# Decoder layer: self-attention over heads moved from VectorE and GpSimd to TensorE with reordering through DRAM, and experts over sorted blocks of rows

## What was changed

Self-attention goes to TensorE. Query, key and value rows of a tile are stored to DRAM and read back in another order, so that a partition holds one head of eight tokens in groups (8 tokens x 16 heads = 128 rows); one matmul for each group of 8 tokens then gives 128 x 128 scores, of which the diagonal 16 x 16 pieces are wanted. The pieces are stored to DRAM and read back with tokens on partitions; the softmax is taken, the probabilities go through DRAM into a block-diagonal tile, and its product with the values goes through DRAM once more to become the usual rows. Rows after cross-attention are scattered to DRAM by expert, two copies of each, with counts kept by matmuls. When all tiles are through, the experts run over 39 blocks of 128 sorted rows, with weights picked by a register offset; outputs are scattered back by row number, and a last pass adds them with their weights and takes the last layer norm. The six-stage loop becomes 22 unrolled steps of seven stages, of which the experts are no longer a part.

```diff
-        def qk_factors(n):
-
-            q = qk[:, HD * PH * n:HD * PH * (n + 1)].rearrange("p (h d) -> p h d", d=HD)
-            k = qk[:, D:2 * D].rearrange("p (t d) -> p t d", d=HD)
-            return (qk_pr[:, PH * n:PH * n + PH], q.unsqueeze(2).to_broadcast([P, PH, H, HD]),
-                    k.unsqueeze(1).to_broadcast([P, PH, H, HD]))
-
-        def av_factors(n):
-
-            return (av_pr[:, PH * n:PH * n + PH],
-                    p_self[:, PH * n:PH * n + PH].unsqueeze(2).to_broadcast([P, PH, HD, H]),
-                    v_dt[:].unsqueeze(1).to_broadcast([P, PH, HD, H]))
-
-        block = es.enter_context(nc.Block())
...
+        d_qkv = dram("d_qkv", (3 * H, P, HD))
+        d_s = dram("d_s", (P, H, H))
+        d_p = dram("d_p", (P, H, H))
+        d_attn = dram("d_attn", (H, P, HD))
+        d_rows = dram("d_rows", (ZROW + P, RW))
+        d_y = dram("d_y", (TRASH + P, D))
...
 @block.sync
+            def step(j):
+                tP, tQ, tA, tB, tC, tD, tF = tiles(j)
+                if tA is not None:
+                    sp.wait_ge(p_stored, 16 * tA + 16)
+                    hold(sp, avs_done, tA)
+                    if tA == 0:
+                        sp.wait_ge(c_diag, 1)
+                    for t in range(T8):
+                        sp.dma_start(p_diag[t::T8, :, H * t:H * t + H],
+                                     d_p[NG * t:NG * t + NG].rearrange("g t h -> t g h")).then_inc(p_loaded, 16)
+                if tP is not None:
+                    sp.wait_ge(qk_out, tP + 1)
+                    sp.wait_ge(v_out, tP + 1)
+                    hold(sp, g_loaded, 16 * tP)
+                    sp.dma_start(d_qkv.rearrange("h n d -> n h d"), qkv).then_inc(qkv_stored, 16)
+                if tQ is not None:
+                    for m in range(2):
+                        sp.wait_ge(s_out[m], 2 * tQ + 2)
+                    hold(sp, s_loaded, 16 * tQ)
+                    for t in range(T8):
+                        sp.dma_start(d_s[NG * t:NG * t + NG].rearrange("g h t -> h g t"),
+                                     s_all[t::T8, :, H * t:H * t + H]).then_inc(s_stored, 16)
+                if tP is not None:
+                    sp.wait_ge(qkv_stored, 16 * tP + 16)
+                    hold(sp, avs_done, tP - 2)
+                    sp.dma_start(qkv_g[tP % 3][:, 0:3 * D].rearrange("p (m f) -> p m f", m=3),
+                                 d_qkv.rearrange("(m h) (t g) d -> (h t) m (g d)", m=3, g=NG)).then_inc(g_loaded, 16)
+                    if tP + 1 < B:
+                        sp.wait_ge(xT_split, 2 * tP + 2)
+                        sp.dma_start(xT_in[:], xT[tP + 1]).then_inc(xT_loaded, 16)
+                if tB is not None and tB + 1 < B:
+                    sp.wait_ge(r1_done, tB + 1)
+                    sp.dma_start(x_in[:], x[tB + 1]).then_inc(x_loaded, 16)
+                if tQ is not None:
+                    sp.wait_ge(s_stored, 16 * T8 * (tQ + 1))
+                    hold(sp, s_subbed, tQ)
+                    sp.dma_start(s_n[:], d_s).then_inc(s_loaded, 16)
+                if tA is not None:
+                    sp.wait_ge(attn_g_out, tA + 1)
+                    hold(sp, attn_loaded, 16 * tA)
+                    sp.dma_start(d_attn.rearrange("h (t g) d -> (h t) g d", g=NG), attn_g[:]).then_inc(attn_stored, 16)
+                if tB is not None and tB + 1 < B:
+                    sp.wait_ge(kv2_done, tB + 1)
+                    sp.dma_start(ctxT_in[:], ctxT[tB + 1]).then_inc(ctxT_loaded, 16)
+                if tA is not None:
+                    sp.wait_ge(attn_stored, 16 * tA + 16)
+                    hold(sp, attnT_done, tA)
+                    sp.dma_start(attn[:].rearrange("n (h d) -> n h d", d=HD),
+                                 d_attn.rearrange("h n d -> n h d")).then_inc(attn_loaded, 16)
+                if tQ is not None:
+                    sp.wait_ge(p_done, tQ + 1)
+                    hold(sp, p_loaded, 16 * T8 * tQ)
+                    sp.dma_start(d_p, p_t[:]).then_inc(p_stored, 16)
+                if j == 2:
+                    sp.dma_start(rt_sb[:], router).then_inc(l_rt, 16)
+                if j == 8:
+                    sp.dma_start(wd_sb[:], wd).then_inc(l_gu, 16)
+                    sp.dma_start(wgu_in[:], wgu).then_inc(l_gu, 16)
+
+            for j in range(STEPS):
...
+            for j in range(STEPS):
+                step(j)
+            sp.wait_ge(t_tail, 1)
+            for e in range(E):
+                at = sp.value_load(cnt_i[0:1, e:e + 1], min_val=0, max_val=e * PITCH + B * P)
+                sp.dma_start(d_rows[bass.ds(at, P)], zero_rows[:]).then_inc(tailed, 16)
+            sp.wait_ge(tailed, 16 * E + 16)
+            for i in range(2):
+                sp.wait_ge(scattered[i], 16 * B)
+            sp.wait_ge(t_rows, 1)
+            for i in range(BLOCKS):
+                if i == 0:
+                    sp.wait_ge(wgu_hid, KC)
+                    sp.wait_ge(wgu_lod, KC)
+                if i >= 3:
+                    sp.wait_ge(b_tr, i - 2)
+                    sp.wait_ge(b_dest, i - 2)
+                row = sp.value_load(row_i[0:1, i:i + 1], min_val=0, max_val=ZROW)
+                sp.dma_start(xb[i % 3][:], d_rows[bass.ds(row, P)]).then_inc(xb_loaded[i % 3], 16)
+            for i in range(3):
+                sp.wait_ge(y_scattered[i], 16 * (BLOCKS // 3))
+            for g in range(4):
+                for k in range(2):
+                    at = k * B * P + g * (B // 4) * P
+                    sp.dma_start(y_in[g][:, k], d_y[at:at + (B // 4) * P].rearrange("(t p) d -> p t d", p=P)
+                                 ).then_inc(y_loaded[g], 16)
+            for t in range(B):
+                sp.wait_ge(f_o, t + 1)
+                sp.dma_start(out[t], o_sb[t % 4]).then_inc(o_stored[t % 4], 16)
+            for i in range(4):
+                sp.wait_ge(o_stored[i], 16 * (B // 4))
+
+        @block.tensor
+        def _(pe):
+            def split_matmul(o, a_hi, a_lo, w_hi, w_lo, c):
+
+                nc.tensor.matmul(o, a_hi, w_hi, start=(c == 0), stop=False)
+                nc.tensor.matmul(o, a_hi, w_lo, start=False, stop=False)
...
 @block.tensor, step: scores and weighted sum of self-attention
+                    for c in range(KC):
+                        for r in range(2):
+                            for b in range(NB):
+                                at = P * (2 * c + r)
+                                ins = nc.tensor.matmul(SS[b][:, at:at + P], qTs[QR * b:QR * b + QR, r, c],
+                                                       kTs[QR * b:QR * b + QR, c], start=True, stop=True,
+                                                       tile_position=(QR * b, 0))
+                                if c == KC - 1 and r == 1:
+                                    ins.then_inc(s_done, 1)
...
+                    for s in range(SG):
+                        for i in range(GH):
+                            g = GH * s + i
+                            at = 2 * D + HD * g
+                            ins = nc.tensor.matmul(X[3][CW * i:CW * i + CW, P * s:P * s + P],
+                                                   qkv_g[tA % 3][:, at:at + CW], p_diag[:, g],
+                                                   start=True, stop=True, tile_position=(0, CW * i))
+                    ins.then_inc(avs_done, 1)
...
 @block.tensor, behind the tiles: one block of experts
+            for i in range(BLOCKS + 3):
+                if i < BLOCKS:
+                    pe.wait_ge(xb_loaded[i % 3], 16 * (i // 3) + 16)
+                    if i >= 2:
+                        pe.wait_ge(b_lo, i - 1)
+                    for c in range(KC):
+                        ins = nc.tensor.transpose(SS[i % 2][:, P * c:P * c + P], xb[i % 3][:, P * c:P * c + P], ident[:])
+                    ins.then_inc(b_tr, 1)
+                    off[i] = pe.value_load(woff_i[0:1, i:i + 1], min_val=0, max_val=(E - 1) * D)
+                n = i - 1
+                if 0 <= n < BLOCKS:
+                    pe.wait_ge(b_hi, n + 1)
+                    pe.wait_ge(b_lo, n + 1)
+                    if n >= 2:
+                        pe.wait_ge(b_hid, n - 1)
+                    for c in range(KC):
+                        ins = split_matmul(SS[2 + n % 2][:, 0:D], xbT_hi[n % 2][:, c], xbT_lo[n % 2][:, c],
+                                           wgu_hi[:, c, bass.ds(off[n], D)], wgu_lo[:, c, bass.ds(off[n], D)], c)
+                    ins.then_inc(b_gu, 1)
+                n = i - 2
+                if 0 <= n < BLOCKS:
+                    pe.wait_ge(b_hid, n + 1)
+                    if n >= 2:
+                        pe.wait_ge(b_htout, n - 1)
+                    nc.tensor.transpose(X[n % 2][:, 0:P], hid[n % 2][:], ident[:]).then_inc(b_ht, 1)
+                n = i - 3
+                if 0 <= n < BLOCKS:
+                    pe.wait_ge(b_htout, n + 1)
+                    if n >= 2:
+                        pe.wait_ge(b_yout, n - 1)
```

(167 more changed lines are left out.)

1466 lines of the change are left out of this document (672 added, 794 removed).

## The computation

```python
# x: 16 x 128 tokens x 256; 16 heads of 16; fp32
def attn(x, wq, wk, wv, wo):            # attention among the 16 heads of each token
    q, k, v = ((x @ w.T).reshape(b, s, 16, 16) for w in (wq, wk, wv))
    scores = einsum('bshd,bstd->bsht', q, k) / sqrt(16)
    return einsum('bsht,bstd->bshd', softmax(scores), v).reshape(b, s, 256) @ wo.T
def xattn(x, ctx, mask, ...):           # usual cross-attention, 16 heads over 128 context rows
    ...                                 # then rs * delta, layer norm with gamma and beta
def ffn(x, router_w, gate, up, down):   # 8 experts of 128, best 2 for each token
    w, idx = top_k(softmax(x @ router_w), 2);  w = w / w.sum()
    return sum over the 2 experts e: w_e * ((silu(x @ gate[e]) * (x @ up[e])) @ down[e])
x = layernorm(x + attn(x)); x = layernorm(x + xattn(x, ctx, mask)); out = layernorm(x + ffn(x))
```

## Baseline

| | |
|---|---|
| median of 3 runs | 537.57 us (537.08 to 541.05) |
| profiled execution, its own time | 539.31 us |
| its span in the profile | 537.6 us |
| mean granted TensorE clock | 0.842 |
| PE busy | 406.0 us (76%), 2500 matmuls |
| PE weight load busy | 314.7 us (59%) |
| DVE busy | 467.4 us (87%), 1021 instructions |
| ACT busy | 263.3 us (49%), 680 |
| POOL busy | 373.6 us (70%), 336 |
| DMA | 11828 packets, 14.29 MB, mean 27 GB/s |

### One profiled run, no edit

The page is one execution under the profiler, slowest core; times in us unless marked ns, Lnnn a source line. Parts: engine busy times, 40 slices in busy tenths (PEclk is TensorE's granted clock), DMA queues, the critical chain, the costliest instruction groups (busy, mean ns, idle before and its releaser), DMA issues. The chain is left out here.

```text
span 537.6 us, 9000 instructions
## 1 busy us (share of the span) xinstructions
PE 406.0 (76%) x2500; PEld 314.7 (59%) x2500; DVE 467.4 (87%) x1021; ACT 263.3 (49%) x680; POOL 373.6 (70%) x336
## 2 busy tenths in 40 slices
PE   3332636696978879696969698887969696979985
PEld 2221525485756767484848576674848474757673
DVE  4999998889999999999999999999999999575462
ACT  3132514364555546364645456464646464546453
POOL 2885967959696969879695969697896967361010
PEclk9565758599898979797978889797979698989898
DMA  6610101000010000010100100000000000000000
GB/s 182 261 37 0 30 2 29 2 23 17 2 35 4 29 10 29 10 29 10 29 10 0 39 0 29 10 29 10 29 10 20 10 20 11 4 28 1 11 12 10
DMA packets 11828, 14.29 MB, mean 27 GB/s; under 512 B 2080, under 2 KB 10656, under 8 KB 11552
## 3 DMA queue, kind: packets, MB, share of 16 engines
q1 hardware_dynamic: 11808, 14.05, 8.2%
HBM read 11.95 MB, written 2.10 MB: 26 GB/s over the span
## 5 line engine op out<-in xcount | busy, mean ns | idle before, releaser
L809 POOL TENSOR_TENSOR qk_pr<-qk 128x512 f32<-128x512 f32 x119 | 158.6, 1358 | 12.5 <-ACT qk L592 12.5
L819 POOL TENSOR_TENSOR av_pr<-p_self,v_dt 128x512 f32<-128x512 f32 x122 | 159.9, 1328 | 0.0
L894 DVE TENSOR_REDUCE s_self<-qk_pr 128x32 f32<-128x512 f32 x128 | 84.9, 671 | 5.3 <-POOL qk_pr L809 2.7
L909 DVE TENSOR_REDUCE av_self<-av_pr 128x32 f32<-128x512 f32 x128 | 84.6, 673 | 0.5 <-POOL av_pr L819 0.3
L444 PE MATMUL U<-ex,v 128*17 128x128 f32 x512 | 33.8, 350 | 63.0 <-DVE ex L935 62.9
L834 POOL TENSOR_TENSOR rstd<-ve,neg_half 128x1 f32<-128x1 f32 x16 | 8.8, 551 | 88.2 <-DVE nm L1001 88.2
L935 DVE TENSOR_SCALAR ex<-ex,ex_top 128x512 f32<-128x512 f32 x64 | 64.8, 1034 | 3.4 <-ACT ex L630 3.4
L412 PE MATMUL G<-wd_sb,hidT 128*128 128x256 f32 x256 | 58.2, 380 | 0.8 <-ACT hidT L592 0.8
L444 PEld LDWEIGHTS U<-ex,v 128*17 128x17 f32 x512 | 9.7, 104 | 81.1 <-DVE ex L935 68.1
L412 PEld LDWEIGHTS G<-wd_sb,hidT 128*128 128x128 f32 x256 | 47.3, 190 | 7.3 <-ACT hidT L592 1.5
L592 ACT ACTIVATE cuT<-U 128x512 f32<-128x512 f32 x16 | 9.6, 597 | 53.2 <-PE U L444 53.2
(11 more groups left out here) (177 smaller groups left out, 1259.6 us busy)
## 6 DMA issues: line engine op xcount, KB each, us to landing
xT_in<-xT_dram SPq DMA_DIRECT2D x16, 128.0 KB, 2.4
x_in<-x_dram SPq DMA_DIRECT2D x16, 128.0 KB, 2.4
ctxT_in<-ctxT_dram SPq DMA_DIRECT2D x16, 128.0 KB, 2.1
wgu_in<-wgu_dram SPq DMA_DIRECT2D x1, 2048.0 KB, 7.7
out_dram<-o_sb SPq DMA_DIRECT2D x16, 128.0 KB, 1.7
wd_sb<-wd_dram SPq DMA_DIRECT2D x1, 1024.0 KB, 9.7
wqkv_in<-wqkv_dram SPq DMA_DIRECT2D x2, 384.0 KB, 3.4
wo_sb<-wo_dram SPq DMA_DIRECT2D x2, 256.0 KB, 4.5
```

The costliest lines, as they stand in the source:

```text
L809: nc.gpsimd.tensor_tensor(*qk_factors(n), ALU.mult).then_inc(qk_prod, step_count(tQ, n, QK_HELP))
L819: nc.gpsimd.tensor_tensor(*av_factors(n), ALU.mult).then_inc(av_prod, step_count(tA, n, AV_HELP))
L894: nc.vector.tensor_reduce(s_self[:, PH * n:PH * n + PH], qk_pr[:, PH * n:PH * n + PH], AX, ALU.add).then_inc(qk_summed, 1)
L909: nc.vector.tensor_reduce(av_self[:, PH * n:PH * n + PH], av_pr[:, PH * n:PH * n + PH], AX, ALU.add).then_inc(av_summed, 1)
```

## On the chip

Slower: a run takes 38.9% more time than it did.

| | before | after |
|---|---|---|
| median | 538.83 us (4 runs) | 748.40 us (4 runs, 744.03 to 754.07) |
| ratio to before | | 1.389, 95% interval 1.378 to 1.400 |
| profiled span | 537.6 us | 746.8 us |
| granted TensorE clock | 0.842 | 0.740 |
| PE busy | 406.0 us | 403.3 us (54%) |

A forecast was written before the change was run, and what follows sets the result against it. GpSimd and VectorE bound the kernel before; SyncE's DRAM round trip would set the step after. First step 15, 16 steps 416, emptying 44, block table 10, experts 118, final pass 28: 631 us, predicted as 630, between 520 and 780.

The forecast's parts named there:

- SyncE's round trip sets the step: Tile steps: GpSimd and VectorE, binding before, lose the products; DRAM round trips issued by SyncE set 26 us a step.
- the step, 26 us forecast: Tile pipeline: at least 19 us of issues, landings and softmax, plus part of the pieces' queue time; 16 steps make 416 us.
- a chain of issues and landings on SyncE's queue of 19 us: One step: sixteen issues 7.7 us, landings and load 1.7, 2.4 and 1.7, softmax handovers 4, other issues 1.5.
- 7 us for the service of short pieces: One step: 12,288 pieces of 64 B take 12 to 23 us of queue time a tile, part adding to the chain.
- 15 to 30 ns assumed: DMA queues: estimated time for one 64 B piece, with 768 pieces a tile on each of 16 engines.
- 3 us for a block of experts, set by TensorE: Expert stage: six matmuls of 300 ns, one of 380, three transposes of about 0.3; 39 serial blocks give 118 us.
- the ends: Outside the 16 steps: first step 15 us, five emptying steps 44, counting and block table 10, final pass 28.
- The rival of a faster end: Whole kernel: pieces hide under waits, steps 19 us, blocks 2.5 us, 495 us; faster by over 1% had chance 0.19.
- The opposite risk: DMA queues: pieces at 40 ns or more, 31 us of queue a tile, about 750 us; no chance of its own given.

The follow-up runs named there:

- The two changes that keep the computation: Changed kernel with the next tile's x load issued at the start of the step and six buffers of row numbers instead of four: 637.55 us, ratio 1.177.

## Afterwards

### Why the direction was right and the size wrong

The prediction was 630 us, 92 us slower than before, within 520 to 780. The kernel took 748.4 us, 210 us slower. The direction held and the range contained the time, but the loss was more than twice what was forecast.

The main cause of the measured outcome: a step of the tile pipeline takes 29.3 us (469 us for 16 steps), about as long as the 29.5 us of before, though VectorE's work in it fell from 28.2 to 11.0 us. It is held by the round trips through DRAM as SyncE issues them, and the experts (147 us) and the final pass (37 us), which used to lie inside the steps, now follow one after another. Four things were then relieved together, with the same arithmetic on the engines and the same bytes: the rows of queries, keys and values stored in long runs, one score store and one load of probabilities in place of eight each, the next tile's x loaded first, and six buffers of row numbers in place of four. The step fell to 17.1 us on average and the kernel to 505.0 us, 0.935 of before. Of the 243 us between the two, 59 came from the wait between expert blocks, by the kernel with the six buffers alone, and 184 from the steps. Both are needed: with the steps relieved but not the blocks an estimate is 505 + 59 = 564 us, still above before. So neither the arithmetic nor the serial place of the experts by itself makes the plan slower; the handling of the transfers does. TensorE's clock can't be the main cause either: one of the four executions of the changed kernel had a mean clock of 0.541 and took 754.1 us, the others 744.0 to 748.6 at 0.732 to 0.740.

**Right: VectorE and GpSimd stop being the limit, and SyncE's round trip sets the step.** Before, VectorE was busy 28.2 us of a step's 29.5. After, VectorE and GpSimd are busy 38% and 24% of the span, and SyncE's issues and the transfers hold 45% of the chain that ended last.

**Too small: the step, 26 us forecast against 29.3 measured, 53 us over 16 steps.** The forecast was a chain of issues and landings on SyncE's queue of 19 us, and 7 us for the service of short pieces, contiguous runs of 64 B. Three terms were mis-sized or left out.

- The issue of a store or load that steps over partitions was put at 0.48 us with its gap, taken from a plain weight load. Ordinary ones of the two groups of eight, the score stores and the loads of probabilities, take about 0.65 us, at 0.17 us more for each of 16 that is 2.7 us a step. With one score store and one load of probabilities in place of eight each, and the same number of 64 B pieces, the kernel took 654.1 us in a single run, 94 us less.
- The store of queries, keys and values in 6144 pieces was counted as time of the queue that partly hides. It lands in 7.5 us, and it holds the issue right behind it for 3.7 us, 3.0 more than an ordinary one. With the same 384 KB in runs of 3 KB it landed in 2.6 us and the kernel took 689.3 us, 59 us less. 376 pieces fewer on each of 16 engines took 4.9 us off the landing, 13 ns a piece, just under the 15 to 30 ns assumed. So the price was somewhat too high, and the place where it is paid was missed: the issue behind has to wait.
- That an early load can stand in the way of a late one through another engine's order was not in the sum. GpSimd opens its step with the next tile's x, in the step looked at waits 19.6 us for it, and has the power of a layer norm behind it, for which ScalarE and then VectorE's softmax wait. With that load issued at the start of the step the kernel took 692.9 us, 56 us less.

Together, as an estimate: the forecast chain was 19 us without pieces, and 2.7 for the issues, 3.0 for the held one and 3.5 for the order (56 us over 16 steps) make 28.2 of the 29.3 measured. The 26 had only the lump of 7 us for pieces in their place. The parts aren't independent: the four single savings, 59, 56, 94 and 59 us, add up to 268, and all four together gave 243.

**Wrong in its reason: 3 us for a block of experts, set by TensorE.** A block took 3.50 us, 29 us more over the stage with its ends (147 against 118), and TensorE wasn't what set it. Row numbers lay in four buffers, so the scatter of one block had to land before that of the next could go. With six buffers a block took 2.07 us and the kernel 689.4 us, 59 us less. So TensorE needs at most 2.07 us, and its cost was overestimated by almost half: the forecast added the durations of ten matmuls and transposes, while in the trace each starts before the one ahead has ended (six of 0.28 to 0.38 us start within 0.7 us). A buffer that is reused too soon, one line in the diff, was overlooked. The two errors partly cancelled, so that the 3 us came near the 3.50 by luck.

**Too small: the ends.** The first step with its loads took 31 us where 15 were forecast, as the first tile goes through a store of 6.0 us and a load of 3.0 us before there is other work. The emptying steps and the block table took 63 against 54, the final pass 37 against 28. Together these are 34 us, and no run was aimed at them. With 53 for the steps and 29 for the experts the terms give the whole distance of 116 us between 631 and the profiled 747.

**The rival of a faster end** (pieces hidden under the waits, 2.5 us for a block, 495 us) missed as a forecast of this kernel. It came close to the time of the kernel with everything relieved, 505 us, but by parts that cancel: a step took 17.1 us on average rather than its 19 and a block about 2.1, while the first step, the emptying steps and the final pass were longer than it had.

**The opposite risk** (pieces at 40 ns or more, about 750 us) named almost the measured 748.4 us, by luck: a piece cost 13 ns, and the time came from the issues, the held one, the order and the scatter.

Left open is whether the pieces can be had at the price of the long runs while being put in their right places, since the kernels with long runs and with single stores worked on wrongly placed numbers. The two changes that keep the computation gave 637.6 us, still 1.177 of before. Sharing the issues between two queues wasn't tried.

### What to carry to other kernels

When work moves to TensorE at the price of a change of layout, count the transfers in the order of the queue that issues them: issues times their own duration, what a transfer of many short pieces does to the issue behind it, and each landing that is waited for. Here that came to 29 us a step against 15 us of TensorE's work at full clock. Ask of each wait at the head of an in-order engine's step what stands behind it, and of each ring of buffers how many transfers it lets be under way; moving one load and adding two buffers of 128 numbers was worth 111 us together. Also compare one steady step with one steady step: the span over the number of tiles had given 33.6 us for before, where the step was 29.5.

### What the runs showed of the hardware

- A plain DMA issue usually took 0.32 to 0.48 us of SyncE and one of 256 pieces of 64 B usually 0.55 to 0.61, but single ones took up to 4.80 us when thousands of pieces stood ahead of them. Such a hold isn't peculiar to short pieces: with all four changes the store of queries, keys and values took 0.32 us to issue in most steps, and 9.01 us in the one where two weight loads of 3 MB together stood ahead of it as well. The profile doesn't count this as busy time of any engine; the line's longest duration gives it away:

```profile
L356 SPq DMA_DIRECT2D d_s<-arena x128: 547/609/4802, 33.5 to 470.6; - x128
```

- 64 B pieces in a store of 6144 drained at 13 ns each on an engine, by the landings of 7.5 us and 2.6 us for 384 and 8 pieces an engine. In the first step, where that store runs alone, the window from 16 to 18 us has the DMA engines 79% busy at only 87 GB/s.
- The granted TensorE clock was 0.74 over the steps of the changed kernel with TensorE 57% busy, and 1.00 (2.4 GHz) in the step of 16.7 us with 89%; over the final pass, with no matmul, it was 0.50 (1.2 GHz). The busy share alone doesn't give it: over the first 31 us it was 1.00 with TensorE 37% busy. The same 3314 matmuls took 403 us of busy time at a mean clock of 0.740 and 343 us at 0.859, and the one execution at 0.541 was 1% longer than those at 0.73 to 0.74.
